# Attention and two expert layers on one core: the first stage's sums split over two blocks, a quarterly output, a tile's rounding between its activations

### Which function is being tuned?

```python
x = x + 0.5 * moe(layernorm(x))
x = x + attention(layernorm(x))
x = x + 0.5 * moe(layernorm(x))

def moe(x):              # 8 experts, the best two of each row; F = 512
    probs = softmax(x @ Wg)
    vals, idx = top_k(probs, 2)
    weights = vals / (sum(vals) + 1e-9)
    out = sum over the two of weight * (silu(x @ W1[e] + b1[e]) @ W2[e] + b2[e])
    return out + 0.1 * (silu(x @ Ws1 + bs1) @ Ws2 + bs2)

def attention(x):        # causal
    q, k, v = x @ W_Q, x @ W_K, x @ W_V          # for each head
    return softmax(mask(q @ k.T / 8)) @ v @ W_out + b_out
```

### What does the change do?

The first expert stage adds only the first two quarters of its results; the attention's block loads and adds the other two. The block of the layer norm is gone: its work is done in the prologue of the attention, with the rows scaled by ScalarE, and in between the first pair's projections and maxima. Every second tile of these maxima goes through `sc[1]`. The empty slots of the second expert stage are written by one DMA from the attention. In both expert stages the rounding of the next tile's columns stands between the second and the third pair of Silu activations, and its low part ahead of the last low half. The last stage asks for all four quarters of its results at once, each with buffers of its own, and writes each quarter of the output when it is summed. The first block no longer waits for the copies of the identity and the mask.

```diff
-        zeroed, made, masked, swapped = (c.sem(x) for x in ("c_zeroed", "c_made", "c_mask", "c_swap"))
+        zeroed, made, masked = (c.sem(x) for x in ("c_zeroed", "c_made", "c_mask"))
...
-                sp.dma_start(g.resid[:, at, :], x.rearrange("b (t p) d -> p (b t) d", p=P)[:, at, :]).then_inc(g.x_loaded[q], 16)
+                sp.dma_start(g.resid[:, at, :], x.rearrange("b (t p) d -> p (b t) d", p=P)[:, at, :]).then_inc(g.rows_loaded[q], 16)
...
-                                 source[(1 - a) * (P // 2):(2 - a) * (P // 2), :]).then_inc(swapped, 16)
-            sp.wait_ge(swapped, 64)
+                                 source[(1 - a) * (P // 2):(2 - a) * (P // 2), :]).then_inc(g.swapped, 16)
...
-def layernorm(nc, g):
...
+    def empty_all(self, sp, stage, few):
+        n = few.shape[1]
+        at = self.sorted[stage][:].rearrange("(p c i) r -> p c (i r)", p=P, i=n)
+        rows = few[:].rearrange("p i r -> p (i r)")
+        sp.dma_start(at, rows.unsqueeze(1).to_broadcast([P, self.slots // P // n, n * self.row])).then_inc(self.emptied, 16)
+def sparse_moe(nc, g, first, weights, routes, final, out=None):
...
+        places = [flat[:, k * RC * D:(k + 1) * RC * D] for k in range(4)]
+        for whole in (act_f[:].rearrange("p f n -> p (f n)"), yall[:].rearrange("p s n -> p (s n)")):
+            places += [whole[:, k * RC * D:(k + 1) * RC * D] for k in range(2)]
+        back_rows = [[places[2 * q + k].rearrange("p (t d) -> p t d", d=D) for k in range(2)] for q in range(4)]
+        NB = 4 if final else 2
...
-                    elif k <= 4:
-                        routes.empty(sp, 1, k - 1, fill)
...
-            for q in range(4):
-                if q >= 2:
-                    sp.wait_ge(done, q - 1)
+            for q in range(NB):
                 for k in range(2):
                     r0 = k * routes.tokens + q * RC * P
-                    sp.dma_start(back_rows[q % 2][k], R[r0:r0 + RC * P, :].rearrange("(t p) d -> p t d", p=P)
-                                 ).then_inc(got[q % 2], 16)
+                    sp.dma_start(back_rows[q][k], R[r0:r0 + RC * P, :].rearrange("(t p) d -> p t d", p=P)).then_inc(g.rows_loaded[q], 16)
+            if final:
+                for q in range(NB):
+                    at = slice(q * RC, (q + 1) * RC)
+                    sp.wait_ge(resid_ready, 2 * q + 2)
+                    sp.dma_start(out.rearrange("b (t p) d -> p (b t) d", p=P)[:, at, :], g.resid[:, at, :]).then_inc(put, 16)
+                sp.wait_ge(put, 16 * NB)
         @block.gpsimd
         def _(pool):
...
-            def low_halves(n):
-                for f in range(FB):
+            def low_halves(n, fs=range(FB)):
+                for f in fs:
...
             for n in range(G, NJ):
                 if n + 1 < NJ:
-                    low_halves(n + 1)
+                    low_halves(n + 1, range(FB - 1))
                 if n + 2 < NJ:
                     low_x(n + 2 - G)
+                if n + 1 < NJ:
+                    low_halves(n + 1, range(FB - 1, FB))
                 if n > G:
                     take_back(n - 1)
                 take_y(n)
             take_back(NJ - 1)
-            for q in range(4):
+            before = 4 if first else 0
+            for q in range(NB):
                 at = slice(q * RC, (q + 1) * RC)
-                dve.wait_ge(got[q % 2], 32 * (q // 2 + 1))
+                dve.wait_ge(g.rows_loaded[q], 16 + 32 * (stage + 1))
                 dve.wait_ge(tp_free, G)
-                tt(g.resid[:, at, :], g.resid[:, at, :], back_rows[q % 2][0], ALU.add).then_inc(resid_ready, 1)
-                dve.wait_ge(resid_ready, 2 * q + 1 + (4 if first else 0))
-                tt(g.resid[:, at, :], g.resid[:, at, :], back_rows[q % 2][1], ALU.add).then_inc(resid_ready, 1)
-                dve.wait_ge(resid_ready, 2 * q + 2 + (4 if first else 0))
-                give(dve, done)
-                if stats_too:
+                for k in range(2):
+                    tt(g.resid[:, at, :], g.resid[:, at, :], back_rows[q][k], ALU.add).then_inc(resid_ready, 1)
+                    dve.wait_ge(resid_ready, before + 2 * q + k + 1)
+                if not final:
                     row_stats(nc, g, q * RC, RC)
...
                 if n + 1 < NJ:
-                    silu(n + 1)
+                    silu(n + 1, range(FB // 2))
                 if n + 2 < NJ:
                     high_x(n + 2 - G)
+                if n + 1 < NJ:
+                    silu(n + 1, range(FB // 2, FB))
...
+        back_rows = [[Pr[2 * s + k][:].rearrange("p a (t d) -> p (a t) d", d=D) for k in range(2)] for s in range(2)]
+        xn = [Pr[4][:, s, :].rearrange("p (t d) -> p t d", d=D) for s in range(2)]
+        moments, std, rstd, shift = (c.sb(x, s) for x, s in (("moments", [P, T, 2]), ("std", [P, T]), ("rstd", [P, T]),
+                                                              ("shift", [P, T])))
+        G = T // QT
         sc = [c.ps(f"sc{s}", [P, 2, CH]) for s in range(2)]
+        xT = [sc[0][:, s, :] for s in range(2)]
+        empty = c.sb("empty", [P, QT, routes.row])
         wide = c.ps("wide", [P, 2, CH])
         one, zp = c.ps("one", [P, CH]), c.ps("zp", [P, CH])
...
+            def results(q):
+                for k in range(2):
+                    r0 = k * routes.tokens + q * S
+                    sp.dma_start(back_rows[q - 2][k], routes.results[r0:r0 + S, :].rearrange("(t p) d -> p t d", p=P)
+                                 ).then_inc(g.rows_loaded[q], 16)
             weights(0)
             sp.dma_start(raw_v, wv.rearrange("d h c -> d (h c)")).then_inc(wv_loaded, 16)
-            batch_x(slice(0, S))
+            results(2)
+            results(3)
+            sp.wait_ge(w_free, 1)
+            weights(1)
             sp.dma_start(bias[:], bo.partition_broadcast(P)).then_inc(bias_loaded, 16)
             for a in range(2):
                 sp.dma_start(wo_sb[a * C:(a + 1) * C, :, :],
-                             wo.rearrange("c (p two) d -> two c p d", two=2)[a]).then_inc(wv_loaded, 16)
-            for n in (1, 2):
-                sp.wait_ge(w_free, n)
-                weights(n)
-            sp.wait_ge(one_ready, one_count(None, "V1"))
+                             wo.rearrange("c (p two) d -> two c p d", two=2)[a]).then_inc(wo_loaded, 16)
+            sp.wait_ge(xl_ready, S // CH)
             batch_x(slice(0, S))
+            sp.wait_ge(w_free, 2)
+            weights(2)
+            sp.wait_ge(xl_ready, G)
+            sp.wait_ge(empty_made, 2)
+            routes.empty_all(sp, 1, empty)
...
+            pool.wait_ge(xn_ready, G)
             nc.gpsimd.tensor_tensor(g.resid[:], g.resid[:], bias[:].unsqueeze(1).to_broadcast([P, T, D]),
                                     ALU.add).then_inc(resid_ready, 1)
...
+                if u is None and i % 2:
+                    dve.wait_ge(odd_ready, i // 2 + 1)
+                    nc.vector.tensor_reduce(out, sc[1][:, :, 0:w], AX_X, ALU.max, negate=True).then_inc(odd_free, 1)
+                else:
+                    dve.wait_ge(wide_ready, wide_count(u, i))
+                    nc.vector.tensor_reduce(out, wide[:, :, 0:w], AX_X, ALU.max, negate=True).then_inc(wide_free, 1)
...
+            def add_results(q):
+                at = slice(q * ST, (q + 1) * ST)
+                dve.wait_ge(g.rows_loaded[q], 16 + 32)
+                for k in range(2):
+                    nc.vector.tensor_tensor(g.resid[:, at, :], g.resid[:, at, :], back_rows[q - 2][k], ALU.add).then_inc(summed, 1)
+                    dve.wait_ge(summed, 3 * (q - 2) + k + 1)
...
+            moments_of(0)
+            nc.vector.memset(f32(ones_r[:]), 1.0)
+            scales_of(0)
+            moments_of(1)
+            scales_of(1)
+            for k in range(NC):
+                nc.vector.memset(f32(NM[k][:]), 0.0)
+                nc.vector.memset(Z[1][k][:], 0.0)
+            nc.vector.memset(pacc[0][:], 1.0)
+            nc.vector.tensor_copy(ident_r[:], g.ident[:]).then_inc(set_ready, 1)
+            low_columns(0)
+            low_columns(1)
+            dve.wait_ge(wv_loaded, 16)
+            nc.vector.tensor_copy(wvh[:], raw_v).then_inc(wv_split, 1)
+            dve.wait_ge(wv_split, 1)
+            nc.vector.tensor_tensor(wvl[:], raw_v, f32(wvh[:]), ALU.subtract).then_inc(wv_split, 1)
+            dve.wait_ge(set_ready, 1)
             low(None, "K0", 0)
             low(None, "K1", 0)
             low(None, "Q1", 0)
             low(None, "Q0", 0)
-            for i in range(NMAX):
-                maximum(None, i)
+            maximum(None, 0)
+            maximum(None, 1)
+            low_columns(2)
+            maximum(None, 2)
+            maximum(None, 3)
+            low_columns(3)
+            add_results(2)
+            maximum(None, 4)
+            moments_of(2)
+            maximum(None, 5)
+            scales_of(2)
+            maximum(None, 6)
+            add_results(3)
+            maximum(None, 7)
+            moments_of(3)
```

(131 more changed lines are left out.)

91 lines of the change are left out of this document (56 added, 35 removed).

### What does the profiler show before the change?

How to read it: one execution, slowest core, us unless ns; L and a number is a source line. 1 busy time by engine, 2 the same in 40 slices (tenths; PEclk the granted TensorE clock), 3 DMA queues, 4 the chain that set the end, 5 groups by cost and what they waited for, 6 DMA issues and landing times. The chain is left out here.

```text
span 2009.7 us, 34483 instructions
## 1 busy us (share of the span) xinstructions
PE 1665.9 (83%) x11952; PEld 1120.8 (56%) x11952; DVE 1072.6 (53%) x1609; ACT 943.8 (47%) x1502; POOL 1060.0 (53%) x795
## 2 busy tenths in 40 slices
PE   4756996269999999999999999999999985929991
PEld 3534774145655655655655655655655655717770
DVE  4543664745455455455555555555555555616662
ACT  4535774124444454454454454454454444717770
POOL 1571555046566566566566566566566540744552
PEclk9888998569999999999999999999999995969996
DMA  7585662400100100100100100100100100325654
GB/s 219 164 272 194 214 215 80 120 27 25 45 26 23 44 26 23 44 26 23 44 26 24 44 25 25 44 24 26 44 23 26 44 23 25 111 87 182 218 170 130
DMA packets 105684, 159.70 MB, mean 79 GB/s; under 512 B 20485, under 2 KB 83338, under 8 KB 97441
## 3 DMA queue, kind: packets, MB, share of 16 engines
q1 hardware_dynamic: 95648, 142.13, 21.7%
q0 software_dynamic: 9984, 16.96, 2.5%
HBM read 82.59 MB, written 44.38 MB: 63 GB/s over the span
## 5 line engine op out<-in xcount | busy, mean ns | idle before, releaser
L1068 POOL TENSOR_TENSOR pacc<-pacc,Pr 128x768 f32<-128x768 f32 (+3 forms) x320 | 548.3, 1713 | 255.2 <-ACT Pr L1234 239.7
L1234 ACT ACTIVATE Pr<-sc 128x1024 f32<-128x1024 f32 (+3 forms) x386 | 309.0, 809 | 325.2 <-PE sc L1385 325.2
L1104 DVE TENSOR_REDUCE halves<-wide 128x2 f32<-128x1024 f32 (+3 forms) x264 | 270.3, 1024 | 208.8 <-PE wide L1357 142.6
L498 POOL DMA_INDIRECT expert_rows<-yall,ring x184 | 192.0, 1044 | 192.6 <-DVE yall L656 149.3
L1398 PE MATMUL zp<-Pr,Vs 128*64 128x512 f32 (+3 forms) x1536 | 290.1, 499 | 0.0
L627 DVE TENSOR_TENSOR act_l<-act_f,act_h 128x512 fp32r<-128x512 f32 x248 | 171.9, 693 | 182.8 <-ACT act_f L748 182.8
L43 POOL TENSOR_TENSOR pacc<-Pr,ones_g 128x1024 f32<-128x1024 f32 x64 | 121.2, 1893 | 260.0 <-ACT Pr L1234 260.0
L1352 PE MATMUL wide<-KH,QH 64*128 64x512 f32 (+3 forms) x792 | 170.9, 428 | 59.5 <-DVE halves L1104 52.3
L492 POOL DMA_INDIRECT sorted_rows<-rows,slot_i x128 | 132.0, 1032 | 125.1 <-DVE expert_i L615 86.8
L1352 PEld LDWEIGHTS wide<-KH,QH 64*128 64x128 f32 x792 | 75.3, 187 | 182.8 <-DVE halves L1104 112.0
L1398 PEld LDWEIGHTS zp<-Pr,Vs 128*64 128x64 f32 x1536 | 93.4, 136 | 142.7 <-issue 126.8
(11 more groups left out here) (187 smaller groups left out, 3544.0 us busy)
## 6 DMA issues: line engine op xcount, KB each, us to landing
wslot<-split_weights SPq DMA_DIRECT2D x47, 1026.5 KB, 5.5
xbh<-xh_g SPq DMA_DIRECT2D x34, 512.0 KB, 2.9
xbl<-xl_g SPq DMA_DIRECT2D x34, 512.0 KB, 3.6
sorted_rows<-ring SPq DMA_DIRECT2D x8, 1495.0 KB, 15.3
ring<-sorted_rows SPq DMA_DIRECT2D x46, 260.0 KB, 6.1
split_weights<-wslot SPq DMA_DIRECT2D x9, 1024.0 KB, 9.8
rows<-expert_rows SPq DMA_DIRECT2D x16, 512.0 KB, 5.5
yall<-in_L_ffn_W SPq DMA_DIRECT2D x16, 256.0 KB, 11.4
```

The lines of the kernel that those rows point to most:

```text
L498: nc.gpsimd.indirect_dma_start(R[:], bass.IndirectOffsetOnAxis(ap=to, axis=0), yrows[r % 4][:, j, :], None, bounds_check=routes.K * routes ...
L1068: nc.gpsimd.tensor_tensor(old, old, new, ALU.add).then_inc(padd_ready, 1)
L1104: nc.vector.tensor_reduce(out, wide[:, :, 0:w], AX_X, ALU.max, negate=True).then_inc(wide_free, 1)
L1234: nc.scalar.activation(Pr[s % NPR][:, :, 0:w], sc[s % 2][:, :, 0:w], ACT.Exp, scale=SCALE).then_inc(p_ready, 1)
```

### How fast was the old version?

| what | before |
|---|---|
| time, median of 3 | 2012.8 us (2010.72 to 2015.76) |
| the profiled execution's own time | 2011.5 us |
| its span | 2009.7 us |
| TensorE, VectorE, ScalarE, GpSimd busy | 83%, 53%, 47%, 53% of the span |
| TensorE busy in 330 to 390 us, granted clock | 12.80 of 60 us, 0.58 |
| TensorE busy in 390 to 436 us, granted clock | 22.17 of 46 us, 0.50 |
| TensorE busy in 436 to 1590 us, granted clock | 1098.55 of 1154 us, 1.00 |
| DMA share in 83 to 100 us | 1.02 |
| DMA share in 1960 to 2009 us | 0.49 |

### What was predicted before the run?

No single engine was taken to bound the changed parts; between first stage and main loop engines take turns. Gains of 25 + 14 + 9 + 1 + 4 = 53 us gave 1960 us, 8 in 10 between 1944 and 1977.

### Faster or slower?

The kernel now needs 3.0% less time.

The changed kernel takes 1952.05 us, the median of 4 runs (1951.0 to 1952.25), against 2012.95 us of the kernel before, measured beside it. The ratio is 0.9696, with a 95% interval of 0.9679 to 0.9712: 61 us less. 1960 us were forecast, with 1944 to 1977 us as the range.

The account below looks back on a forecast made before the run.

Parts of the forecast that it names:

- five terms: Gains forecast: 25 us attention prologue, 14 us routed tiles, 9 us emptying moved, 1 us start, 4 us end; 53 us together.
- the attention's prologue: Between first stage and main loop: first maximum near 381 us, scores 32 to 35 us later, main loop some 25 us earlier.
- half of the first stage's sums leaving their block: End of the first stage: VectorE gets free at 362.70 us and not at 371.1.
- two quarters of the rows ahead of the projection: Attention's prologue: only two quarters of the rows normalized first, so the first projection can start near 372 us.
- Rounding between the Silu activations: Both expert stages: rounding after the fourth of eight activations frees TensorE's input about 0.3 us earlier; 46 tiles, about 14 us.
- The emptying out of the first stage: First expert stage: without 6 MB of emptying, weights are stored earlier and three weight loads overlap the scatter; 9 us.
- Start and end: Start no longer waits for small copies, 1 us; at the end the output goes by quarters, 4 us.
- The rival: Main loop: TensorE's granted clock falls from 1.00 to 0.93, about 80 us more, 2040 us; slower by over 0.3%: chance 0.03.

### Why was the prediction right, and where its terms missed?

The forecast of 1960 us came out at 1952.05 us. The change made the kernel 61 us faster, and no single part of it did. The forecast added up five terms to 53 us. The same five are 59.5 us by the two profiles, and four of them came out larger than forecast.

**The main cause is the attention's prologue, 26.2 us of the 59.5 us of span.** From the first sum of the first stage's results to the attention's first scores it takes 58.35 us and no longer 84.56. The forecast had 25 us, with the first maximum near 381 us and the scores 32 to 35 us behind it. Counted from the same first sum the first maximum would have been at 381.4 us, and the stretch behind took 31.2 us. So the size was right. Its reasons were so only in part, and in part the size is luck. The forecast began with half of the first stage's sums leaving their block, 8.4 us earlier for VectorE. That saved nothing: with all sums put back into the first stage the kernel took 1951.36 us, and the way from the first sum to the first scores 58.12 us against 58.35. From the first maximum to the scores VectorE is busy for 24.55 of 31 us, and without the sums for 16.41 of 23.3 us: it paid there for the sums that it had not done before. The forecast also put 9 us between the first projection and the first maximum, where it had been 15.77, and gave no reason. It took 9.71 us, because of a wait that the forecast did not name.

What did count, as far as it was taken apart:

- Of the rows' eight tiles of 512, two are normalized before the first projection and the rest in between the maxima, instead of all eight first. With all sums in the first stage in both, the kernel took 1959.13 us with all eight first and 1951.36 us with two; that is 7.8 us, 7.5 by the profiles and 10.5 by the ratios to the kernel before. (The forecast spoke of two quarters of the rows ahead of the projection; it is two tiles of eight, one quarter.)
- A wait was wider than its need: before, VectorE split the value weights only when the output weights, two later loads, had landed as well. With that wait alone narrowed the kernel before took 2009.84 us against 2015.2 us, 5.4 us less.
- The second buffer for the maxima is worth 2.7 to 4.8 us: with one buffer the kernel took 1956.74 us.

That leaves some 5 to 11 us of the 26.2, if the terms add up, that no run separates. Part of it is the boundary between the blocks: in the kernel before the normalized columns were ready 5.3 us before the first projection, which waited for the attention's weights, asked for only when its block began. TensorE's clock is not part of it: the granted clock up to the scores was 0.50 before and 0.50 to 0.52 in the changed kernel.

**Rounding between the Silu activations: forecast 14 us, measured 15.7 by the marks of the two profiles and 16.7 to 17.8 with the old order put back** (1969.83 us). The mechanism was as told: the next tile's low part no longer waits for all eight activations. The size was 0.3 us a tile in the forecast; 7.13 us became 6.68, 0.45 us, of which 0.34 are left on the mean of 23 tiles, because the first tile gains nothing and the tail from the last rounding to the last result is 1.5 to 1.6 us longer.

**The emptying out of the first stage: forecast 9 us, measured 8.3 by the two profiles and 12.1 to 13.8 with it put back** (1965.89 us, first routed columns at 166.27 instead of 154.18). The reason holds in each step: the last stores of weights are asked for at 121.72 and not at 139.23, their first three loads at 132.02 and not at 150.38, under the scatter, and the first rows of slots no longer queue behind them. Why putting it back costs more than the two profiles differ by stays open. In the attention the same 6 MB cost nothing that the profiles show, where the DMA engines had been 0.08 busy.

**Start and end: forecast 1 and 4 us, measured 2.3 and 7.0.** By the marks of the two profiles the end is the largest miss. At the start the wait for the copies of the identity and the mask cost more than the 1 us: the first stage asks for its first weights at 9.54 and no longer at 11.79. At the end, after the last sum, the kernel before needed 9.4 us for one transfer of 2 MB; now three of four quarters have been asked for by then, and the rest takes 3.6 us, which is 5.8 us. The last sum itself comes 1.2 us earlier after the request for the results, whose loads have no waits between them any more. The forecast gave its 4 us without a working, so no step of it can be named. The DMA engines were 0.73 busy over 1977 to 2009 us before, and 0.92 over 1924 to 1950 us now, so there had been room for this. Neither end was run alone, and the end of the separate store block falls into the 7.0 us too.

**The rival did not occur.** The way to a slower kernel was a fall of TensorE's clock in the main loop, with 2040 us. Its granted clock stayed at 1.00 over 1152 us, with 1096.44 us busy against 1096.55. (At 0.93 the busy time would have grown by 83 us.)

### What carries over to other kernels?

Work that is moved to another stage gains only if its engine does not set the pace there: put it back alone before crediting it. Here half of the sums were moved, and putting them back cost nothing. What did pay was asking, at each stage's start, which smallest part of the data the first product needs, and what else each wait includes: eight tiles where two do, three loads where one does, 2 MB of output where three quarters could have left. And in a loop that hands one value from engine to engine, put the hand-over in the middle of the busy engine's work as soon as its input is there, and judge the gain by the step that then ends last.

### What did the runs show of the hardware?

A VectorE cast from SBUF to SBUF stood still beside a GpSimd instruction. In a version of the changed kernel that normalizes all eight tiles before the first projection it took 7.13 us for 128x1024 numbers, instead of 0.63 to 0.70 us in the other kernels, until GpSimd's add of 8.88 us had ended (384.70 us, the cast 385.25). In the kernel before a cast of only 128x8 numbers took 2.54 us, from 11.86 to 14.40, beside a GpSimd memset from 11.78 to 14.37. A small operation with two sources in SBUF had the same fate in the changed kernel, 1.45 us instead of 0.17; timelines of its VectorE and GpSimd:

```profile
417.79 1.45 DVE L1080 TENSOR_TENSOR NM<-halves 128x8 fp32r<-128x8 f32 x1
```

```profile
417.32 1.89 POOL L43 TENSOR_TENSOR pacc<-Pr,ones_g 128x1024 f32<-128x1024 f32 x1
```

The Trainium skill, "SBUF — State Buffer", section "SBUF: two separate sides", says that VectorE and GpSimd share one pair of ports as an exclusive lock, held for the whole instruction by the one that starts first, against a VectorE operation in a 2-port mode, or one with two inputs in SBUF while GpSimd's reads SBUF. These traces agree: in all three the GpSimd instruction starts first, and VectorE's ends 0.03 to 0.55 us behind it. VectorE's subtractions that read one input from PSUM went on at 0.69 us beside the same GpSimd add of 8.88 us.

TensorE's clock in the prologue was not the same from one execution to the next, with the same instructions and waits ahead of it. The changed kernel and the one with a single buffer for the maxima are the same up to the first maximum. The first product of the second pair of projections in each, behind the same 1.50 us of waiting:

```profile
357.67 0.76 PE L1390 MATMUL wide<-xh_g,wh 128*128 128x512 f32 x1 [1.50 <-DVE KL L1062]
```

```profile
358.83 0.47 PE L1387 MATMUL wide<-xh_g,wh 128*128 128x512 f32 x1 [1.50 <-DVE KL L1062]
```

In the first it ran at 1.2 GHz, in the second at 2.4 GHz, and from the first projection to the first maximum they took 9.71 us (granted clock 0.50) and 7.58 us (0.80). So a single profile does not show what a wait costs in clock. In the kernel before TensorE idled 7.58 us ahead of these products, and its granted clock stayed at 0.50 over the maxima. With VectorE's split of the value weights no longer waiting for the output weights it idled 1.50 us there, the mean over the maxima was 0.62, and the first maximum's product took 0.49 instead of 0.80 us. That the shorter wait brought the higher clock is possible and not shown: the changed kernel idled 1.50 us as well and stayed at 0.50.
